# First expert layer with the weights stationary, tiles in pairs, bias added where PSUM is read, one gelu function

## The diff under test

The first layer is turned round: a block of 128 x 128 weights is stationary and the rows of the tile move, so that its outputs come with the hidden units on the partitions. Then the activations need no transposes before the second layer, and the bias is one number per partition. It is added where PSUM is read: by ScalarE together with the gelu function (in place of sigmoid and product) for the first half, by VectorE for the second. For this, columns of biases for all 144 tiles are built once before the stage by small matmuls with a one-hot table. Two tiles make a pair, which is one step of every engine; the ring of loaded tiles grows from 8 to 12. The copy of the turned rows out of PSUM goes from ScalarE to VectorE. The table of picks that the bias matmuls used, and the three-part split of the biases, go. The core of the diff, mostly its added lines (the removed ones stand in the listing above):

```diff
+    PAIRS = 6
+    RING = 2 * PAIRS
+    LAST = STEPS // 2
+    FIRST, SECOND, SCALE = 1, 2, 3
+    GELU_MAX = LIMIT / (1.0 + math.exp(-ALPHA * LIMIT))
...
+                q = m * PAIRS + c
+                for r in range(2):
+                    pool.wait_ge(y_ready, 2 * q + r + 1)
+
+                    back, before = divmod(c - 1, PAIRS)
+                    wait(pool, result_sent[2 * before + r], 16 * (m + back + 1))
+                    apart(pool)
+                    slot = 2 * c + r
+                    pool.indirect_dma_start(
+                        sums[r], bass.IndirectOffsetOnAxis(ap=tiles[:, slot, TOKEN:TOKEN + 1].bitcast(U32), axis=0),
+                        y_t[:, c % 2, r * D:(r + 1) * D], None, bounds_check=last_token, oob_is_err=False,
+                        compute_op=ALU.add).then_inc(result_sent[slot], 16)
...
+            def scale_result(m, q, c):
+
+                act.wait_ge(y_done, q + 1)
+                back, before = divmod(c - 2, PAIRS)
+                for r in range(2):
+                    wait(act, result_sent[2 * before + r], 16 * (m + back + 1))
+                    act.activation(y_t[:, c % 2, r * D:(r + 1) * D], bank[6 + c % 2][:, r * D:(r + 1) * D], ACT.Copy,
+                                   scale=tiles[:, 2 * (c % PAIRS) + r, GATE:GATE + 1]).then_inc(y_ready, 1)
+
+            def high(q, c):
+
+                act.wait_ge(act_ready, q + 1)
+                wait(act, y_done, q - 1)
+                act.activation(act_hl[:, c % 2, 0:2 * D], act_t[:, c % 2, :], ACT.Copy,
+                               scale=A_SCALE / H_SCALE).then_inc(high_ready, 1)
+
+            def gelu(q, c):
+
+                act.wait_ge(ha_done, q + 1)
+                wait(act, act_ready, q - 1)
+                for r in range(2):
+                    for h in range(C):
+                        at = slice(r * D + h * P, r * D + (h + 1) * P)
+                        last = act.activation(g_t[:, c % 2, at], bank[2 + c % 2][:, at], ACT.Gelu_apprx_sigmoid,
+                                              bias=bias_cols[:, h, bass.ds(2 * q + r, 1)], scale=1.0 / H_SCALE)
+                last.then_inc(gelu_done, 1)
...
+                q = m * PAIRS + c
+                if live(q - SCALE):
+                    back, of = divmod(c - SCALE, PAIRS)
+                    scale_result(m + back, q - SCALE, of)
+                if live(q - SECOND):
+                    high(q - SECOND, c - SECOND)
+                if live(q - FIRST):
+                    gelu(q - FIRST, c - FIRST)
...
+            pe.wait_ge(w_low, 3 * E)
+            pe.wait_ge(experts_ready, 1)
+            pe.matmul(bank[4][0:E, 0:STEPS], ones[0:1, 0:E], step_bf[:, :], start=True,
+                      stop=True).then_inc(experts_spread, 1)
+            pe.wait_ge(onehot_ready, 1)
+            for n in range(O // P):
+                last = pe.matmul(bank[6 + n // 2][:, n % 2 * STEPS:(n % 2 + 1) * STEPS], b1_split[:, n * P:(n + 1) * P],
+                                 step_onehot[:, :], start=True, stop=True)
+            last.then_inc(bias_cols_done, 1)
             pe.wait_ge(tables_ready, 1)
+            pe.wait_ge(bias_cols_ready, 1)
+
+            def turn_rows(m, q, c):
+
+                wait(pe, u_copied, q - 1)
                 to = bank[c % 2][:, :].bitcast(F16)
+                for r in range(2):
+                    slot = 2 * c + r
+                    pe.wait_ge(tile_loaded[slot], 16 * m + 16)
+                    of = tiles[:, slot, 0:D].bitcast(F16)
+                    for k in range(4):
+                        last = pe.transpose(to[:, (4 * r + k) * P:(4 * r + k + 1) * P], of[:, k * P:(k + 1) * P],
+                                            ident16[:, :])
                 last.then_inc(u_turned, 1)
 
+            def first(to, q, c, half):
+
+                for r in range(2):
+                    at = start_of(2 * c + r)
+                    for f in range(C):
+                        n = 0
+                        for h in range(C):
+                            for u_part, w_part in ((0, 0), (1, 0), (0, 1)):
+                                n += 1
+                                last = pe.matmul(
+                                    to[:, r * D + f * P:r * D + (f + 1) * P],
+                                    W[:, bass.ds(at + (w_part * W1PART + h * O + half * D + f * P), P)],
+                                    utp[:, c % 2, (4 * r + 2 * u_part + h) * P:(4 * r + 2 * u_part + h + 1) * P],
+                                    start=(n == 1), stop=(n == 3 * C))
+                return last
+
+            def first_a(q, c):
+                pe.wait_ge(u_copied, q + 1)
+                wait(pe, gelu_done, q - 1)
+                first(bank[2 + c % 2], q, c, 0).then_inc(ha_done, 1)
+
+            def first_b(q, c):
+                wait(pe, clipped, q - 1)
+                first(bank[4 + c % 2], q, c, 1).then_inc(hb_done, 1)
+
+            def second(q, c):
+                pe.wait_ge(low_ready, q + 1)
+                wait(pe, y_ready, 2 * q - 2)
+                for r in range(2):
+                    at = start_of(2 * c + r)
+                    n = 0
+                    for h in range(C):
+                        for a_part, w_part in ((0, 0), (1, 0), (0, 1)):
+                            n += 1
+                            of = (2 * C * a_part + C * r + h) * P
+                            last = pe.matmul(bank[6 + c % 2][:, r * D:(r + 1) * D], act_hl[:, c % 2, of:of + P],
+                                             W[:, bass.ds(at + (2 * W1PART + w_part * W2PART + h * D), D)],
+                                             start=(n == 1), stop=(n == 3 * C))
                 last.then_inc(y_done, 1)
...
+                q = m * PAIRS + c
+                if live(q - FIRST):
+                    first_a(q - FIRST, c - FIRST)
+                if live(q):
+                    for r in range(2):
+                        pe.load(starts[2 * c + r], step_at[0:1, bass.ds(2 * q + r, 1)])
+                    turn_rows(m, q, c)
+                if live(q - FIRST):
+                    first_b(q - FIRST, c - FIRST)
+                if live(q - SECOND):
+                    second(q - SECOND, c - SECOND)
...
+            def low(q, c):
+
+                dve.wait_ge(high_ready, q + 1)
+                dve.scalar_tensor_tensor(out=act_hl[:, c % 2, 2 * D:4 * D], in0=act_t[:, c % 2, :],
+                                         scalar=A_SCALE / H_SCALE, in1=act_hl[:, c % 2, 0:2 * D],
+                                         op0=ALU.mult, op1=ALU.subtract).then_inc(low_ready, 1)
+
+            def rows_out(q, c):
+
+                dve.wait_ge(u_turned, q + 1)
+                wait(dve, hb_done, q - 1)
+                dve.tensor_copy(utp[:, c % 2, :], bank[c % 2][:, :].bitcast(F16)).then_inc(u_copied, 1)
+
+            def activate(q, c):
+
+                dve.wait_ge(gelu_done, q + 1)
+                dve.tensor_scalar(g_t[:, c % 2, :], g_t[:, c % 2, :], GELU_MAX, None,
+                                  ALU.min).then_inc(gelu_capped, 1)
+                dve.wait_ge(hb_done, q + 1)
+                for r in range(2):
+                    for h in range(C):
+                        at = slice(r * D + h * P, r * D + (h + 1) * P)
+                        last = dve.tensor_scalar(b_t[:, c % 2, at], bank[4 + c % 2][:, at],
+                                                 bias_cols[:, C + h, bass.ds(2 * q + r, 1)],
+                                                 (LIMIT + 1.0) * H_SCALE, ALU.add, ALU.min)
+                last.then_inc(clipped, 1)
+                dve.wait_ge(gelu_capped, q + 1)
+                dve.wait_ge(clipped, q + 1)
+                wait(dve, high_ready, q - 1)
+                dve.scalar_tensor_tensor(out=act_t[:, c % 2, :], in0=b_t[:, c % 2, :],
+                                         scalar=(1.0 - LIMIT) * H_SCALE, in1=g_t[:, c % 2, :],
+                                         op0=ALU.max, op1=ALU.mult).then_inc(act_ready, 1)
```

More of the change, by code:

```diff
@@ L23 @@
+import math
 from contextlib import ExitStack
@@ L93, in moe_block @@
     W2PART = C * D
-    PICK = 2 * (W1PART + W2PART)
-    WE = PICK + P
+    WE = 2 * (W1PART + W2PART)
     SCORE_SCALE = float(D // HEADS) ** -0.5
@@ L119, in moe_block @@
         W = sb("W", [P, E * WE], F16)
-        bias_rows = sb("bias_rows", [96, O], BF16)
+        b1_split = sb("b1_split", [E, O])
+        part_index = sb("part_index", [P, 1])
+        step_bf = sb("step_bf", [1, STEPS], BF16)
+        step_onehot = sb("step_onehot", [E, STEPS])
         ident = sb("ident", [P, P])
@@ L125, in moe_block @@
         ones = sb("ones", [P, P], BF16)
-        wqs = sb("wqs", [P, C, D])
-        wks = sb("wks", [P, C, D])
+        wqk = sb("wqk", [P, 2, C, D])
+        wqs, wks = wqk[:, 0], wqk[:, 1]
+        bias_cols = wqk[:].rearrange("p w c d -> p (w c d)")[:, 0:O // P * STEPS].rearrange(
+            "p (n s) -> p n s", n=O // P)
         wvT = sb("wvT", [P, C, D])
@@ L182, in moe_block @@
```

(161 more changed lines are left out.)

3 lines of the change are left out of this document (removed).

## The computation

```python
# t: normed tokens; G: gate of each token for each expert, zero but for its top 4
h = jnp.einsum('mh,eoh->emo', t, w1) + b1[:, None, :]        # 512 outputs an expert
a = jnp.minimum(h[..., ::2], LIMIT)                          # LIMIT = 7.0
b = jnp.clip(h[..., 1::2], -LIMIT, LIMIT)
act = a * jax.nn.sigmoid(ALPHA * a) * (b + 1.0)              # ALPHA = 1.702
y = jnp.einsum('emi,edi->emd', act, w2) + b2[:, None, :]
delta = jnp.einsum('me,emd->md', G, y)
```

## Where the time went without the edit

| | |
|---|---|
| median of 3 runs (lowest to highest) | 753.48 us (750.71 to 753.65) |
| span of the profiled execution | 751.9 us |
| busy share of the span: TensorE, VectorE, ScalarE, GpSimd | 80%, 75%, 49%, 56% |
| chain that ended last, by engine | TensorE 62%, VectorE 12%, DMA 9% |
| the same by line | first layer L997 24%, second layer L1018 12%, bias L992 5%, rows turned L984 4%, activations turned L1007 4% |
| VectorE, clip of 128 x 256 f32 out of PSUM (L1420) | 144 times, 424 ns each; 62.2 us idle before it, for the first layer |
| ScalarE, rows out of PSUM (L753) | 144 times, 585 ns each; 179.6 us idle before it, for the transposes |
| GpSimd, adding results (L555) | 144 times, 1545 ns each; 148.0 us idle before it, for ScalarE |

### One profiled run, no edit

The page is one execution under the profiler, slowest core; times in us unless marked ns, Lnnn a source line. Parts: engine busy times, 40 slices in busy tenths (PEclk is TensorE's granted clock), DMA queues, the critical chain, the costliest instruction groups (busy, mean ns, idle before and its releaser), DMA issues.

```text
span 751.9 us, 17130 instructions
## 1 busy us (share of the span) xinstructions
PE 602.0 (80%) x4091; PEld 418.8 (56%) x4092; DVE 560.3 (75%) x1656; ACT 366.6 (49%) x924; POOL 424.8 (56%) x355
## 2 busy tenths in 40 slices
PE   0789597697745004999999999999999999997884
PEld 0678486576644001566666666666666666664553
DVE  6546859869468558788888888888888888888386
ACT  1145364364443010555555555555555555556483
POOL 6101367677675766355555555555555555556574
PEclk9999799698755555899999999999999999999698
DMA  7493432633533443256555655565555656650684
GB/s 246 151 359 103 141 140 86 210 120 105 198 119 121 155 148 91 36 93 101 94 93 91 102 93 95 95 97 95 98 88 94 98 92 98 93 96 15 224 272 176
DMA packets 76332, 94.38 MB, mean 126 GB/s; under 512 B 11472, under 2 KB 61920, under 8 KB 76304
## 3 DMA queue, kind: packets, MB, share of 16 engines
q1 hardware_dynamic: 49424, 60.34, 27.0%
q0 software_dynamic: 26880, 33.72, 25.9%
HBM read 45.49 MB, written 50.61 MB: 128 GB/s over the span
## 4 chain that ended last, share of the span: by engine, by line
PE 62%; DVE 12%; DMA 9%; issue 6%; POOL 5%; ACT 3%; SPq 1%; DVEq 0%; POOLq 0%; ACTq 0%
PE bank L997 24%; PE bank L1018 12%; PE bank L992 5%; PE bank L984 4%; PE bank L878 4%; PE bank L1007 4%; POOL expert_rows L507 3%; PE bank L835 3%; DMA W<-result_sums 2%; DVE W L1265 2%; PE bank L844 2%; DMA result_sums<-area 2%; DMA raw<-in_L_ffn_w 2%; POOL W L576 2%; PE bank L899 1%
## 5 line engine op out<-in xcount | busy, mean ns | idle before, releaser
L555 POOL DMA_INDIRECT result_sums<-area x144 | 222.5, 1545 | 177.1 <-ACT area L741 148.0
L997 PE MATMUL bank<-W,area 128*128 x864 | 214.3, 385 | 0.0
L753 ACT COPY area<-bank 128x512 f16<-128x512 f16 x144 | 84.3, 585 | 179.6 <-PE bank L984 179.6
L507 POOL DMA_INDIRECT expert_rows<-stage,row_i x128 | 128.5, 1004 | 67.0 <-issue 38.2
L997 PEld LDWEIGHTS bank<-W,area 128*128 128x128 f16 x864 | 84.7, 98 | 76.9 <-issue 3.9
L1018 PE MATMUL bank<-W,area 128*128 x864 | 117.8, 273 | 0.0
L1420 DVE TENSOR_SCALAR area<-bank 128x256 f32<-128x256 f32 x144 | 61.1, 424 | 62.3 <-PE bank L997 62.2
L984 PE MATMUL bank<-ident,area 128*128 128x128 f16 x576 | 56.6, 222 | 47.3 <-DMA area<-expert_rows 47.2
L984 PEld LDWEIGHTS bank<-ident,area 128*128 128x128 f16 x576 | 44.7, 99 | 82.8 <-DMA area<-expert_rows 48.6
L1018 PEld LDWEIGHTS bank<-W,area 128*128 128x128 f16 x864 | 78.3, 98 | 6.9 <-issue 0.2
L1439 DVE SCALAR_TENSOR_TENSOR area<-area 128x256 f32<-128x256 f32 x144 | 61.2, 425 | 15.0
(11 more groups left out here) (170 smaller groups left out, 885.1 us busy)
## 6 DMA issues: line engine op xcount, KB each, us to landing
area<-expert_rows SPq DMA_DIRECT2D x144, 129.0 KB, 2.6
raw<-in_L_ffn_w SPq DMA_DIRECT2D x32, 256.0 KB, 3.2
result_sums<-zero_rows SPq DMA_DIRECT2D x2, 4096.0 KB, 22.2
W<-result_sums SPq DMA_DIRECT2D x32, 256.0 KB, 4.8
X<-in_L_attn_x SPq DMA_DIRECT2D x8, 512.0 KB, 4.7
raw<-in_L_ffn_w SPq DMA_DIRECT2D x32, 128.0 KB, 3.5
out<-W SPq DMA_DIRECT2D x8, 512.0 KB, 3.5
result_sums<-area POOLq DMA_INDIRECT x144, 3.9
```

The lines of the kernel that those rows point to most:

```text
L507: pool.indirect_dma_start(rows, bass.IndirectOffsetOnAxis(ap=row_i[:, side, j * TOP + k:j * TOP + k + 1], axis=0), stage[:, j % 2, k, :], ...
L555: pool.indirect_dma_start(sums[c % 2], bass.IndirectOffsetOnAxis(ap=tiles[:, c, TOKEN:TOKEN + 1].bitcast(U32), axis=0), y_t[:, c % 4, :], ...
L753: act.copy(utp[:, c % 2, :], bank[c % 2][:, :].bitcast(F16)[:, 0:4 * P]).then_inc(u_copied, 1)
L997: last = pe.matmul(to, utp[:, c % 2, (2 * u_part + h) * P:(2 * u_part + h + 1) * P], W[:, bass.ds(at + (w_part * W1PART + h * O), O)], sta ...
```

## Forecast, written ahead of the run

TensorE was taken to bound the expert stage: a pair falls from 5.34 us to 4.45 to 4.55, 72 x (5.34 - 4.5) = 60 us saved, less about 4 us at the start, giving 697 us, 8 in 10 between 682 and 740.

## Measured

The edit cost 10.6% of the run time.

The kernel became slower: 835.62 us (829.76 to 837.52, four runs) against 753.57 us (750.71 to 755.48, four runs) beside it, a ratio of 1.106 with a 95% interval of 1.101 to 1.112. The 82 us lie in the expert stage. From the first row transposes to ScalarE's last result it took 400 us before (291.1 to 691.2 us) and takes 486 us now (289.5 to 775.9 us).

A forecast was written before the change was run, and what follows sets the result against it.

The forecast's parts named there:

- What bounds the stage: Expert stage: TensorE's work fills nearly all of a tile's 2.67 us; VectorE and ScalarE wait for it in every tile.
- The savings: Per pair of tiles in the expert stage: two bias matmuls go, 0.43 us together, and eight activation transposes, 0.46 us.
- The price of the first layer: Expert stage, first layer of a pair: 48 matmuls of 128 columns at 56 ns each, 2.7 us.
- The way to the other side that I named: First layer's 48 register-addressed loads held to 0.11 us each: 7.1 us a pair, kernel about 885 us; slower 0.20.
- The start: Start of the expert stage: the rows' copy out of PSUM moves to VectorE, busy until 295.9; costs about 4 us.
- GpSimd with time to spare: Expert stage: results go out in pairs, which still leaves GpSimd idle time; no size given.

## Review

### Why the prediction was wrong

The main cause of the 835.62 us (753.57 before): turning the first layer round cut its matmuls from 512 columns to 128 and put a register-computed address in front of most of the weight loads, and TensorE's instruction stream didn't deliver these as fast as the array took them. In the trace the address instructions start at least 0.124 us apart, so the 32 of a pair need 4.0 us, where the 48 matmuls need 2.7. With the low part of the first layer's weights replaced by the high part, which takes away 16 of these 32 address instructions and leaves all matmuls and weight loads in place, the kernel took 711.95 us instead of 835.62; with expert 0's weights at fixed addresses in the first layer it took 709.01. Both are 6% faster than the kernel before, but the one leaves out the product with the low part and the other the choice of the expert.

- **What bounds the stage: right.** I took TensorE as what sets the pace, before and after. It does, but by its instruction stream and not by its matmuls. After the change VectorE, ScalarE and GpSimd wait for it still, and ScalarE sat idle for 246 us before its scaling of the second layer's result.
- **The savings: right, but too small to show.** The bias matmuls and the transposes of the activations are gone, and the row transposes (0.45 us a pair) and the second layer (1.32 us) take what I had said.
- **The price of the first layer: this step failed.** I priced its 48 matmuls of 128 columns at 56 ns, from transposes of the same shape. The shape was no error: at fixed addresses 24 of them, each with a fresh load, took 1.34 us, 56 ns each. But the transposes' addresses are constants, and in the first layer 32 address instructions a pair stand between the matmuls (28 recorded at 46 ns each, and four at 55 to 64 that read the tile's start), 0.124 us or more from start to start. So 24 took 1.87 us. Twice 0.53 us over 72 pairs is 76 us. The sum had the array's time for the matmuls and put the time to feed them at nothing.
- **A term that the sum didn't have.** Each pair fetches two weight addresses into registers, 0.30 us each. The kernel before did that as often and TensorE had no wait for it; that its six matmuls of 0.21 us gave the stream time to run ahead is the likely reason, and no run tested it. After the change the stream is behind, and TensorE stood idle for 0.82 us a pair. With these fetches left out from the seventh pair on, and all else the same, the kernel took 773.49 us, 62 us less. With fixed addresses in the first layer and the fetches still there, the idle time was gone as well: it is a consequence of the same overload. With half of the address instructions 12.8 us of it were left in 300 us, so the fetches weren't fully covered there.
- **The way to the other side that I named** was close: the address from a register holds the loads to the 0.11 us of the second layer's rows, 7.1 us a pair and 885 us. The place was right and the mechanism half so. The 0.11 us were the array's own time for 256 columns and said nothing of the stream: with fixed addresses in both layers the second layer's 12 matmuls still took 1.32 us. The pair took 6.54 us, made of 78 ns a matmul and the idle time of the fetches; that it came near 7.1 was in part luck. I had given "slower" one chance in five, on no row that showed the stream's pace. The trace of the kernel before had it: from 340 to 680 us its first layer's neighbouring address instructions start 0.119 us apart at the least and 0.124 at the median. At that pace the 32 of a pair come to 4.0 us.
- **The start: right.** The copy of the first rows moved to a busy VectorE, and I put 4 us on it; it now starts 4.95 us after the transposes instead of 0.6.
- **GpSimd with time to spare: right, but its transfers weren't priced.** With fixed addresses in both layers and no fetches, GpSimd was busy for 197 of 300 us. But the transfers that it starts follow one another: the chain of waits goes through the adding of results into DRAM for 92% of the middle of the stage, at 4.77 us a pair. The kernel took 712.18 us so, and 709.01 with the fetches and the second layer's addresses kept: 12 to 15 more than the 697 forecast, with the price of the first layer out of the way.

The Trainium skill has a figure that fits the result for another reason. The Trainium skill, "TensorE: Matmul & The Clock Gate", section "Back-to-back issue gap", gives about 81 ns as the sustained spacing of pairs of weight load and matmul at 128 columns, and about 56 ns for a single gap. By the first, an estimate of 48 x 81 ns is 3.9 us for the first layer of a pair. The trace of the changed kernel has 78 ns and seems to agree; with the address instructions gone or halved, the same stream of loads and matmuls ran at 56 ns, so here the 81 is no limit of the array or of its loads.

### What to carry to other kernels

Before cutting matmuls into shorter ones, count what the engine's stream has to deliver for each: a weight load and a matmul at constant addresses kept up at 56 ns per 128 columns, but two address instructions for three matmuls did not (2 x 0.124 us against 3 x 0.056), and one for three did. Where an instruction's row is shorter than the distance to the next of its kind, the distance is what to count. An operand that is chosen at run time belongs on the side where one address serves many columns, or its addresses have to be shared by matmuls that follow each other. A fetch into a register cost TensorE nothing where the stream was well ahead of the array, and stood in the way in full where it was behind; so idle time put down to "issue" right behind short matmuls is a sign to look at the sequencer's rows.

### What the runs showed of the hardware that I had not expected

- An address instruction of TensorE's sequencer is recorded at 46 ns, but the next one started no sooner than 124 ns after it (133 on average in the stage after the change), with one, two or three weight loads between them. Where the stream was the limit, taking eight away saved 0.53 us, at least 66 ns each. Why they keep this distance is open.
- What they cost depends on the array's time beside them: 2016, 864 and none of these instructions in the first layer gave 835.6, 712.0 and 709.0 us, since 16 a half layer need more than its 1.34 us of matmuls and 8 need less.
- A fetch from SBUF into one of TensorE's registers takes 0.30 us by its row. Two of them, with the address instruction in front of each, cost 0.93 us a pair (6.54 against 5.61) with the stream behind. With fixed addresses in the first layer they cost nothing that the trace shows: TensorE had no wait in front of the transposes in 300 us.
